# The gated feed-forward of layer 2 by pairs of tiles, and four operations of the first scan moved from VectorE to ScalarE

### What does this kernel compute?

```python
# layer 0, first sublayer
delta = softplus(einsum(dt_proj_w, dt_lo) + dt_proj_b)
state = state * exp(delta * A) + (delta * u) * B_t      # over the tokens
y = (sum over states of state * C_t + D * u) * silu(z)

# layer 2, second sublayer: fwht is the normalised Walsh-Hadamard transform
def h_bitlinear(x, w):
    return einsum("bsh,oh->bso", act_quant(fwht(x)), weight_quant(w))
def act_quant(x):                                       # one scale for each token
    scale = 127.0 / clip(max(abs(x)), 1e-5)
    return clip(round(x * scale), -128, 127) / scale
x = x + h_bitlinear(silu(h_bitlinear(ln(x), w_gate)) * h_bitlinear(ln(x), w_up), w_down)
```

### Which lines change?

In the scan, one plus the exponential becomes a ScalarE activation for both halves. For the second half the casts of the split go to ScalarE as well, the logarithm stands at step 10 instead of 12, and the activation of the gates stands by itself at step 13. The feed-forward is rewritten as `gated_stage`: statistics, normalisation, transposes, transform and quantisation go by four pairs of tiles; GpSimd takes the roots and normalises pairs 1 to 3; the last two pairs are transformed and quantised inside the first two slots. `PairNorm` is already in the kernel. What changes only names is left out.

```diff
             def exponentials(h):
                 a.wait_ge(abs_ready, 2 * h + 2)
                 nc.scalar.activation(t_exp[:, :, columns(h)], t_one[:, :, columns(h)], ACT.Exp, scale=-1.0).then_inc(exp_ready, 1)
+                a.wait_ge(exp_ready, h + 1)
+                nc.scalar.activation(t_one[:, :, columns(h)], t_exp[:, :, columns(h)], ACT.Identity, bias=c.ones[:, 0:1]).then_inc(one_ready, 1)
...
+            def cast_parts():
+                a.wait_ge(raw_ready, 1)
+                nc.scalar.copy(bc[:, columns(1)], raw[:, :]).then_inc(cast_ready, 1)
+
+            def cast_rests():
+                a.wait_ge(rest_ready, 1)
+                nc.scalar.copy(bc[32:64, columns(1)], rest[32:64, :])
+                nc.scalar.copy(mid[64:96, :], rest[64:96, :]).then_inc(cast_ready, 1)
...
                 if n + 1 < STEPS:
                     copy_b(n + 1)
                 decays(n)
-                if n == STATES - 4:
-                    logarithm(1, gates if load else None)
+                if n == 3:
+                    cast_parts()
+                if n == 5:
+                    a.wait_ge(bc_ready, 1)
+                    cast_rests()
+                if n == 10:
+                    logarithm(1)
+                if n == 13 and load:
+                    nc.scalar.preload_act_table_set("silu_and_others")
+                    gates()
+                    nc.scalar.preload_act_table_set("exp_and_others")
...
-            def add_one(h):
+            def correct(h):
                 cs = columns(h)
-                v.wait_ge(exp_ready, h + 1)
-                nc.vector.tensor_scalar(t_one[:, :, cs], t_exp[:, :, cs], 1.0, None, ALU.add).then_inc(one_ready, 1)
                 v.wait_ge(one_ready, h + 1)
+                v.wait_ge(relu_ready, 2 * h + 2)
...
+            def take_rest():
+                v.wait_ge(cast_ready, 1)
+                nc.vector.tensor_tensor(rest[:, :], raw[:, :], bc[:, columns(1)], ALU.subtract).then_inc(rest_ready, 1)
+
+            def take_last_part():
+                v.wait_ge(cast_ready, 2)
+                nc.vector.tensor_tensor(bc[64:96, columns(1)], rest[64:96, :], mid[64:96, :], ALU.subtract).then_inc(bc_ready, 1)
...
-                if n == 4:
-                    v.wait_ge(raw_ready, 1)
-                    take_bc(1, raw[:, :])
-                if n == 6:
-                    add_one(1)
+                if n == 5:
+                    take_rest()
+                if n == 7:
+                    take_last_part()
+                if n == 8:
+                    correct(1)
```

```diff
 # gated_stage, TensorE
+            turn_pair(0)
+            turn_pair(1)
+            transform_pair(0)
+            turn_pair(2)
+            transform_pair(1)
+            turn_pair(3)
+            turn_xq(0)
             def slot(n, has):
                 if has(1):
                     turn(n - 1)
                 if has(0):
                     hidden(n, 0)
+                if n == 0:
+                    turn_xq(1)
+                if n < 2:
+                    transform_pair(n + 2)
                 if has(LAG):
                     turn_integers(n - LAG)
                 if has(0):
                     hidden(n, 1)
                 if has(1):
                     transform(n - 1)
+                if n in (1, 2):
+                    turn_xq(n + 1)
 # ScalarE
-            ln.scalar(nc, a)
+            nc.scalar.preload_act_table_set("silu_and_others")
             a.wait_ge(had_in, 16)
             nc.scalar.copy(had_r[:, :, :], had[:, :, :]).then_inc(had_rounded, 1)
-            ln.scalar_parts(nc, a, c, xt)
+            for p in range(PAIRS):
+                round_pair(p)
+            copy_xq(0)
...
             # in the slots: copy_xq(1) after first(0, 0); copy_xq(n + 1) after copy_wide(n - 1) for n of 1 and 2
 # GpSimd
+            ln.root(nc, pool, 0)
+            for p in range(1, PAIRS):
+                ln.root(nc, pool, p)
+                ln.tiles(pool, nc.gpsimd, c, p)
             for n in range(NT):
                 stages(n)
 # VectorE
-            ln.vector(nc, v, chain, c)
-            ln.vector_parts(nc, v, c, xt)
...
+            def quantise(p):
+                v.wait_ge(x_turned, p + 1)
+                bank = c.bank[:, PAIR[p], :].rearrange("p (t d) -> p t d", t=2)
+                chain.done(nc.vector.tensor_reduce(peak[:, pair(p)], bank, AX, ALU.max, apply_absolute_value=True))
+                chain.done(TS(peak[:, pair(p)], peak[:, pair(p)], x_norm, 1e-5, ALU.mult, ALU.max))
+                chain.done(nc.vector.reciprocal(inv[:, pair(p)], peak[:, pair(p)]))
+                chain.done(TS(qscale[:, pair(p)], inv[:, pair(p)], QMAX * x_norm, None, ALU.mult))
+                for i in range(2):
+                    ins = TS(xr[:, 2 * p + i, :], bank[:, i, :], qscale[:, 2 * p + i:2 * p + i + 1], ROUND, ALU.mult, ALU.add)
+                chain.done(ins)
+                TS(xq[:, pair(p), :], xr[:, pair(p), :], ROUND, QMAX, ALU.subtract, ALU.min).then_inc(xq_ready, 1)
...
+            ln.statistics(nc, chain, c, 0)
+            ln.statistics(nc, chain, c, 1)
+            ln.tiles(v, nc.vector, c, 0)
+            ln.statistics(nc, chain, c, 2)
+            split_pair(0)
+            ln.statistics(nc, chain, c, 3)
+            chain.done(TS(w_back[:, :], wscale, 1.0 / QMAX, None, ALU.mult))
+            split_pair(1)
+            quantise(0)
+            split_pair(2)
+            quantise(1)
             def slot(n, has):
                 if has(0):
                     for h in range(2):
                         gate(n, h)
+                        if n == 0 and h == 0:
+                            split_pair(3)
+                if n < 2:
+                    quantise(n + 2)
```

More of the change, by code:

```diff
@@ L539, in exponentials, with logarithm @@
                 nc.scalar.activation(t_exp[:, :, columns(h)], t_one[:, :, columns(h)], ACT.Exp, scale=-1.0).then_inc(exp_ready, 1)
-            def logarithm(h, between=None):
+                a.wait_ge(exp_ready, h + 1)
+                nc.scalar.activation(t_one[:, :, columns(h)], t_exp[:, :, columns(h)], ACT.Identity, bias=c.ones[:, 0:1]).then_inc(one_ready, 1)
+            def logarithm(h):
                 nc.scalar.preload_act_table_set("natural_log")
@@ L731, in _ @@
                                         ALU.mult).then_inc(diag_ready, 1)
-            add_one(0)
+            correct(0)
             finish_delta(0)
@@ L2591, in run_slots, with gated_stage @@
         slot(n, lambda k: 0 <= n - k < NT)
[L2594 to L2610, removed]
+def gated_stage(nc, c):
+    with Stage(nc, "ffn2") as s:
+        ln = PairNorm(s, "ln")
+        NW = 3
+        wq = [c.wq[:, i, :] for i in range(NW)]
+        wscale = c.wscale[:, 0:NW]
+        w_back = s.sb("w_back", [P, NW])
         peak = s.sb("peak", [P, NT])
@@ L2625, in bitnet_stage @@
         magic = s.sb("magic", [P, 1])
[L2626 to L2637, removed]
+        had = s.sb("had", [P, KD, DM])
+        had_r = s.sb("had_r", [P, KD, DM], F32R)
+        xt = s.sb("xt", [P, 2, KD, N], F32R)
+        actT = s.sb("actT", [P, 2, FT, P])
+        wide = [s.sb("wide0", [P, FF]), s.sb("wide1", [P, FF]), s.sb("wide2", [P, 2, FF]), s.sb("wide3", [P, 2, FF])]
+        had_rounded, had_in, v_chain = s.sem("had_rounded"), s.sem("had_in"), s.sem("v_chain")
+        pair_turned, pair_rounded, pair_split = s.sem("pair_turned"), s.sem("pair_rounded"), s.sem("pair_split")
         x_turned, xq_ready, xq_turned, xqT_ready = s.sem("x_turned"), s.sem("xq_ready"), s.sem("xq_turned"), s.sem("xqT_ready")
@@ L2649, in bitnet_stage @@
         G0_, U0_, T0, W0, Q0, D0 = 0, 1, 2, 4, 6, 7
+        PAIRS = NT // 2
+        PAIR = (T0, W0, Q0, D0)
         bankb = lambda k: c.bank[:, k, :].bitcast(BF16)
         half = lambda h: slice(h * HALF, (h + 1) * HALF)
+        pair = lambda p: slice(2 * p, 2 * p + 2)
+        tokens = lambda p: slice(2 * p * P, (2 * p + 2) * P)
+        by_kt = lambda ap: ap.rearrange("p (k l) -> p k l", k=KD)
         in_w = lambda i: wq[i].rearrange("p (t f) -> p t f", t=KD)
         out_w = wq[-1].rearrange("p (t d) -> p t d", t=FT)
-        wide_norm = FF ** -0.5 if gated else 1.0
@@ L2655, in bitnet_stage, with turn_pair, transform_pair @@
-        x_norm = DM ** -0.5 if gated else 1.0
-        LAG = 4 if gated else 3
-        READY = 2 if gated else 1
+        wide_norm, x_norm = FF ** -0.5, DM ** -0.5
+        LAG = 4
+        READY = 2
         @block.sync
         def _(sp):
-            if gated:
-                sp.dma_start(had[:, :, :], c.d["had"]).then_inc(had_in, 16)
+            sp.dma_start(had[:, :, :], c.d["had"]).then_inc(had_in, 16)
         @block.tensor
         def _(pe):
-            if gated:
-                ln.tensor_transposes(nc, pe, c)
+            def turn_pair(p):
+                pe.wait_ge(ln.xn_ready[p], 1)
+                for kt in range(KD):
+                    for i in range(2):
```

(160 more changed lines are left out.)

27 lines of the change are left out of this document (8 added, 19 removed).

### Where does the old version spend its time?

The page is one execution under the profiler, slowest core; times in us unless marked ns, Lnnn a source line. Parts: engine busy times, 40 slices in busy tenths (PEclk is TensorE's granted clock), DMA queues, the critical chain, the costliest instruction groups (busy, mean ns, idle before and its releaser), DMA issues. The chain is left out here.

```text
span 1148.5 us, 16488 instructions
## 1 busy us (share of the span) xinstructions
PE 886.1 (77%) x4956; PEld 646.0 (56%) x4956; DVE 872.8 (76%) x1517; ACT 607.9 (53%) x1219; POOL 537.9 (47%) x430
## 2 busy tenths in 40 slices
PE   6666766899996899999999977577777764666645
PEld 2122225687776789898989963244444443355423
DVE  5798997788876588888788879898877727465575
ACT  5536524433333678778787847444544442355146
POOL 0576642355443546464554501146757630257452
PEclk7689996899998899999999987589999996789558
DMA  4000007011101010000001012034555540000001
GB/s 110 0 0 1 0 1 250 28 45 37 37 27 46 14 29 15 27 26 15 27 14 27 1 42 83 1 91 99 117 118 122 120 89 13 1 1 1 0 1 37
DMA packets 39588, 49.24 MB, mean 43 GB/s; under 512 B 7713, under 2 KB 32177, under 8 KB 38801
## 3 DMA queue, kind: packets, MB, share of 16 engines
q1 hardware_dynamic: 33392, 39.71, 11.3%
q0 software_dynamic: 6144, 8.92, 4.6%
HBM read 40.87 MB, written 7.75 MB: 42 GB/s over the span
## 5 line engine op out<-in xcount | busy, mean ns | idle before, releaser
L631 POOL TENSOR_TENSOR ssm_dbu<-ssm_du,ssm_b_sb 128x1024 f32<-128x1024 f32 x31 | 73.1, 2360 | 61.8 <-ACT ssm_b_sb L574 38.7
L2202 POOL TENSOR_TENSOR attn_k<-attn_kg,attn_rk 128x512 fp32r<-128x512 f32 x32 | 41.3, 1291 | 128.4 <-ACT attn_rk L2112 112.3
L1714 DVE TENSOR_TENSOR_SCAN mix_state<-bank,mix_dbu 128x1024 f32<-128x1024 f32 x32 | 73.2, 2287 | 20.5 <-POOL mix_dbu L1621 16.1
L321 PE MATMUL bank<-moe_xt,moe_w1s 128*128 128x512 f32 x288 | 75.4, 413 | 7.8 <-ACT moe_act L908 7.8
L1633 POOL DMA_INDIRECT sum_rows<-mix_y,mix_row x32 | 51.1, 1598 | 63.9 <-ACT mix_y L1517 49.4
L696 DVE TENSOR_TENSOR_SCAN ssm_state<-bank,ssm_dbu 128x1024 f32<-128x1024 f32 x32 | 73.1, 2286 | 10.3 <-ACT bank L564 7.7
L935 ACT CAST moe_hid<-moe_scaled 128x512 fp32r<-128x512 f32 x48 | 28.4, 620 | 97.8 <-DVE moe_scaled L1051 97.8
L2132 ACT ACTIVATE attn_probs<-bank,attn_shift,attn_rq 128x256 f32<-128x256 f32 x128 | 71.5, 566 | 4.8 <-DVE attn_shift L2251 4.1
L321 PEld LDWEIGHTS bank<-moe_w2s,moe_hid 128*128 128x128 f32 x576 | 72.2, 192 | 1.9
L321 PE MATMUL bank<-moe_w2s,moe_hid 128*128 128x256 f32 x576 | 72.8, 283 | 0.0
L321 PEld LDWEIGHTS bank<-moe_xt,moe_w1s 128*128 128x128 f32 x288 | 55.0, 195 | 25.9 <-ACT moe_act L908 14.0
(11 more groups left out here) (428 smaller groups left out, 2529.6 us busy)
## 6 DMA issues: line engine op xcount, KB each, us to landing
mix_gu<-in_gu SPq DMA_DIRECT2D x32, 256.0 KB, 3.4
moe_w<-in_w SPq DMA_DIRECT2D x24, 256.0 KB, 2.6
attn_wqkv<-in_wqkv SPq DMA_DIRECT2D x16, 256.0 KB, 2.7
mix_down<-in_down SPq DMA_DIRECT2D x32, 128.0 KB, 2.0
moe_wraw<-in_up SPq DMA_DIRECT2D x2, 1024.0 KB, 12.9
moe_wraw<-in_down SPq DMA_DIRECT2D x2, 1024.0 KB, 14.8
attn_wo<-in_wo SPq DMA_DIRECT2D x16, 128.0 KB, 2.5
X<-in_x SPq DMA_DIRECT2D x2, 512.0 KB, 6.3
```

Source lines behind the costliest of these rows:

```text
L321: ins = nc.tensor.matmul(out, x(i), y(j), start=not into and first and n == 0, stop=into or (last and n == len(terms) - 1), skip_group_che ...
L631: nc.gpsimd.tensor_tensor(dbu[:, r, :, :], du[:, :, columns(h)], b_sb[:, r, :].unsqueeze(1).to_broadcast([P, 2, HALF]), ALU.mult).then_inc ...
L1714: nc.vector.tensor_tensor_scan(flat(state[:, n % 2, :, :]), flat(c.bank[:, DECAY:DECAY + 2, :]), flat(dbu[:, n % 2, :, :]), 0.0, ALU.mult, ...
```

### What were the times without the change?

| | before |
|---|---|
| median of three runs | 1151.48 us (1146.38 to 1155.25) |
| the profiled execution's own time | 1150.39 us |
| its span in the profile | 1148.5 us |
| TensorE busy | 886.1 us, 77% |
| VectorE busy | 872.8 us, 76% |
| ScalarE busy | 607.9 us, 53% |
| GpSimd busy | 537.9 us, 47% |

### Faster or slower?

The kernel now needs 1.6% less time.

The changed kernel took 1132.0 us, the median of four runs (1130.15 to 1135.2), beside 1150.41 us before on the same chip: 0.9843 of the time, 95% interval 0.9816 to 0.9869. The profiled execution took 1133.58 us with a span of 1131.6 us, 16.9 us under the span before. TensorE is busy for 880.8 us of it (78%), VectorE for 872.8 us (77%), ScalarE for 613.2 us (54%), GpSimd for 549.1 us (49%): nearly the same busy time in a shorter span.

The account below looks back on a forecast made before the run. The prediction took layer 2's feed-forward to open with a serial chain over eight tiles and the first scan to be bound by VectorE. Gains of 7.5 and 4 us summed to 11.5 us, giving 1140.0 us, between 1133.0 and 1147.0.

Parts of the forecast that it names:

- The head of the feed-forward: Layer 2's feed-forward, before the slots: first hidden matmul 14.5 us after the start, 9.5 us earlier, table load off the path.
- The 3.3 us charged for the late pairs inside the first slots: Layer 2's feed-forward: deferred pairs cost 3.3 us in the first slots, where engines take turns, leaving net gain 7.5 us.
- The scan: First scan, bound by VectorE: moving casts and one plus and splitting logarithm from gates was to gain 4 us net.
- the casts moved to ScalarE: First scan: casts of 3.3 us together leave VectorE, but gain nothing because of about 3.2 us of new idle time.
- VectorE's new wait: First scan: ScalarE casts VectorE's remainder, copies B and takes exponentials before VectorE scans on; about 3.2 us idle.
- the one plus moved to ScalarE: First scan: one plus the exponential, an operation of 2.25 us, leaves VectorE.
- The logarithm and the gates, now apart: First scan: splitting them removes most of a 3.15 us wait and some catching up behind it, about 3 us.
- The 1.4 us charged to the first half: First scan, first half: the one plus now stands ahead of ScalarE's copies and the logarithm, making them 1.4 us later.

### Why the prediction missed: the head came as reckoned, the charge behind it did not

The main cause of the measured outcome is the shorter head of layer 2's feed-forward. With the feed-forward by pairs alone the kernel took 1134.61 us, 14.4 us under the kernel before; with the scan's change alone 1146.21 us, 2.8 under it. With both it took 1132.0 us, outside the forecast 1133.0 to 1147.0 us and 8.0 us below the likeliest case of 1140.0. In the changed kernel's profile the feed-forward is 11.72 us shorter, and its first gate, the first product of the gated pair that VectorE forms, comes 11.71 us earlier.

- **The head of the feed-forward: right.** The preparation ahead of the slots was to shorten because it goes by pairs of tiles, and the first hidden matmul was put 14.5 us into the stage; it came at 14.37, 24.27 before. (24.3 - 14.5 makes 9.8 us; the sum went on with 9.5.) That the last pair's transposes, behind six tiles that GpSimd normalises, hold it up showed too. With the table load of 1.28 us gone from in front of the first activation, the first gate came 11.71 us earlier, where 9.5 and 1.3 had been summed.
- **The 3.3 us charged for the late pairs inside the first slots: the step that failed.** The last two pairs are transformed and quantised inside the first two slots, and the charge counted this work as if it stood in the path of the engines that take turns. The stage ended 11.72 us earlier, as much as the first gate did: no net charge. With this work left out of the slots the last gate came 0.8 us earlier, the stage was 0.68 us shorter and the kernel no faster (1133.06 us): the term measured 0.8 us at most, not 3.3. Without the work VectorE waited 2.82 and 3.53 us for ScalarE ahead of slots 1 and 2, and most of the work went into those waits. From tile 0's first gate to tile 3's it took 21.88 us before, 20.43 with the late work left out and 21.62 with it in: the slots themselves had become 1.4 us faster, and the work took most of that. All of the 1.4 us lie in slot 0, and its length went with TensorE's granted clock there: 6.54 us at 0.52 of full speed before, 6.45 at 0.53 with the scan's change alone, 5.42 at 0.86 with all pairs ahead of the slots, 5.09 at 1.00 with the late work left out. Slots 1 and 2 took 15.34 us together in the kernel before and in both of the last two. The first four hidden matmuls took 1.04 us together instead of 1.89. No run changed the clock by itself, so that it is the cause is argued and not shown. Put ahead of the slots instead, the same work made the stage 7.25 us longer, and the kernel took 1142.93 us.
- **The last stage: not in the sum.** The change does not touch it, and the forecast put it at nothing. It took 71.6 to 71.8 us in the three profiles with the late pairs' work inside the slots or left out, 74.2 in the two with the old feed-forward, and 73.4 with all pairs ahead of the slots. Its instructions are the same. TensorE's granted clock in it was 0.74 instead of 0.71 after the change, and in its first 11 us 0.60 instead of 0.50. Why the clock rose sooner there was not isolated.
- **The scan: 4 us forecast, 2.1 measured, for other reasons than the sum's.** That the casts moved to ScalarE bring nothing was right: VectorE's new wait for them was put at 3.2 us and measured 3.46. That the one plus moved to ScalarE brings 2.25 us was wrong. Up to the start of scan 12, counted from 0, the stage had lost 0.45 us (56.25 from the first scan, 55.80 before): two VectorE operations that had fallen beside GpSimd's normalisation now began inside its multiplication of two tensors and took 2.15 instead of 0.93 and 2.58 instead of 1.46 us. Most of the 2.25 us reads as such a wait too: the same one plus took 0.69 us at 26.33, with GpSimd idle, and at 70.08 it began inside a multiplication that ended at 71.78. When it left, its neighbour stood in that wait. The logarithm and the gates, now apart, brought 3.2 us by scan 15 (3 forecast). The 1.4 us charged to the first half, where the one plus now stands ahead of ScalarE's copies, were hidden in the profiles before and after: the copy of B that stands ahead of the first scan waited for four matmuls of 3.78 us on TensorE in both, and the first scan came 15.26 and 15.25 us after the first cast of the split of B and C. In the profiles of the four other kernels TensorE ran these matmuls faster, in 3.10 to 3.37 us, and the charge showed: 12.64 us with the old scan, 13.81 in all three with the new one, so 1.2 us. Later the loop gave back 0.65 us, among it a wait of 0.73 us for TensorE.

So the misses went opposite ways: 3.3 us of charge that was not due net of the faster slot 0, 2.6 us of the last stage, 0.9 us at the first gate and 0.5 us in stretches outside the change, against 1.9 us too much for the scan; 1.5 us lie between the profiled span's gain of 16.9 us and the runs' 18.4, and the last 1.1 in the kernel before, 1151.48 us when the forecast was made and 1150.41 beside the changed one. That the scan's miss took back part of the others is luck.

The operations that lengthened behave alike beside GpSimd's multiplication. The softplus's correction, two SBUF inputs of 128x1024 in f32, took 1.23 us while GpSimd was idle (at 27.37), and 2.58 us when begun 0.85 us into a 2.35 us GpSimd instruction: it ended 1.1 us behind that instruction's end, about as long as the operation takes alone, as if it had waited the instruction out. The scans, with one input in PSUM, took 2.28 to 2.29 us throughout, beside GpSimd or not. The Trainium skill's page "SBUF — State Buffer", section "Who interferes with whom", says that a VectorE instruction with two SBUF inputs contends with a GpSimd instruction that reads SBUF, and that the one that comes second is blocked until the other is done; these rows agree. The rows beside GpSimd's normalisation do not show this wait: before, the subtraction of 0.93 us at 62.49, also with two SBUF inputs, lies inside a normalisation of 62.16 to 63.55 and ended ahead of it. The profile's spans on GpSimd are rough, and which of the two held up the other there stays open.

### What carries over to other kernels?

When a pipeline of tiles begins behind a serial preparation of all tiles, try letting it begin after the first tiles, with the rest of the preparation in its first slots, if the engines wait for each other there. Here VectorE waited 2.82 and 3.53 us in them, that start was worth 7.25 us of 11.72, and cutting the preparation into pairs without it, with the table load moved and GpSimd's share, 4.47. Before charging for work that moves into a loop, subtract the idle time that the loop's rows show in those very slots; before crediting an operation that leaves VectorE, look at which GpSimd instruction its neighbours will then fall beside.

### What was not expected of the hardware?

- TensorE's clock in an untouched stage moved with the change ahead of it. In the last stage's first 11 us the granted clock was 0.50 before, so all at the lower level of 1.2 GHz, and 0.60 after, in part at 2.4 GHz; with the scan's change alone it was 0.50 again. The first eight matmuls of one line, timeline rows before and then after:

```profile
1081.04 3.62 PE L2378 MATMUL bank<-sel,XNT 128*128 128x256 f32 x8
```

```profile
1066.71 2.92 PE L2406 MATMUL bank<-sel,XNT 128*128 128x256 f32 x8
```

- A change of ScalarE's tables cost its load and no more: in the scan after, the activation ahead of it ended at 28.29, the load at 28.31 took 1.28 us, and the logarithm began at 29.61. The Trainium skill's page "ScalarE: Activation LUTs", section "What ACT_TABLE_LOAD costs", gives about 1.28 us for the load, which agrees, and about 2.66 us with a drain for every switch; the measurement decides, and here it was 1.3.
